# Channel attention: another split of four PSUM banks among the turned probabilities, the mixed output and the turned rows

### What does this kernel compute?

```python
xn  = instance_norm(x)                        # per row of x, 256 elements
cn  = instance_norm(ctx)
n   = Wn @ xn + bn;  m = Wm @ cn + bm         # "mn", 64 x 256
l   = Wl @ ctx                                # "ml" (its bias is added after the mixing)
p   = softmax(n.T @ m, axis=-1)               # "scores", "p": 256 x 256 per batch entry
o   = l @ p.T + bl                            # "pT", then "mo"
x   = x + (Wo @ o + bo)                       # "out"
```

### Which lines change?

The turned probabilities go to bank 2 of both PSUM tensors (those of the first half), the mixed output with the output projection to bank 3 of the second tensor, the turned rows to bank 3 of the first. The first turning of probabilities waits for `s_acc` 2, the first mixing for `s_acc` 4. Four matmuls without use of their result (`warm(4)`, in slot 3, 128x512 each) are taken out.

```diff
@@ inorm_tensor
     def turn_probs(i):
         pe.wait_ge(*done["p"].at(i))
         if i == 0:
-            pe.wait_ge(m.s_acc, 4)
+            pe.wait_ge(m.s_acc, 2)
         if i >= 1:
             pe.wait_ge(*done["pT1"].at(i - 1))
         for b in range(2):
             for s in range(2):
                 for c in range(2):
-                    last = pe.transpose(m.pT_ps[:, b, s * D + c * P:s * D + (c + 1) * P],
+                    last = pe.transpose(m.pT_ps[b][:, s * D + c * P:s * D + (c + 1) * P],
                                         m.p1[i % 2][:, 2 * b + c, s * P:(s + 1) * P], m.ident[:, :])
...
     def mix(i):
         a = i % 2
         pe.wait_ge(*done["ml"].at(i))
+        if i == 0:
+            pe.wait_ge(m.s_acc, 4)
         if i >= 1:
             pe.wait_ge(*done["x"].at(i - 1))
...
-    def warm(n):
-        keep_warm(pe, m.n_ps, m.h_parts[0][:, 0, 0:512], n)
-
...
         turn(slot - 5)
-        if slot == 3:
-            warm(4)
         scores(slot - 1)
@@ inorm_scalar, turn_probs
-            act.activation(m.p1T[i % 2][:, b, :], m.pT_ps[:, b, :], ACT.Copy).then_inc(*done[f"pT{b}"].did(i))
+            act.activation(m.p1T[i % 2][:, b, :], m.pT_ps[b], ACT.Copy).then_inc(*done[f"pT{b}"].did(i))
@@ build
-        m.pT_ps, m.mo_ps, m.n_ps = m.ps[0][:, 2:4, :], m.ps[1][:, 2, :], m.ps[1][:, 3, :]
+        m.pT_ps, m.mo_ps, m.n_ps = [x[:, 2, :] for x in m.ps], m.ps[1][:, 3, :], m.ps[0][:, 3, :]
```

### What does the profiler show before the change?

One profiled execution on the slowest core, in us unless ns is written; L12 is line 12 of the kernel. 1 busy time (PEld: TensorE's weight loads), 2 busy tenths in 40 slices (PEclk: granted clock), 3 DMA queues, 4 the chain that ended last, 5 costly groups with the idle time before them and its releaser, 6 DMA issues.

```text
span 976.9 us, 21455 instructions
## 1 busy us (share of the span) xinstructions
PE 939.9 (96%) x8300; PEld 791.9 (81%) x8300; DVE 590.4 (60%) x974; ACT 463.3 (47%) x1026; POOL 416.9 (43%) x572
## 2 busy tenths in 40 slices
PE   6999999988999999999999999999999999999998
PEld 4777777976789888998897888898888888678776
DVE  5899986768434443344465443344436766999883
ACT  4677875258543334233343333333332434566565
POOL 2164345858366243342257343342322862343231
PEclk9999999999999999999999999999999999999999
DMA  9100000320021111111101111111100100000000
GB/s 294 43 23 2 2 2 15 124 55 2 1 59 52 48 54 28 48 38 48 55 7 55 50 54 40 35 38 48 54 23 17 50 6 1 1 2 6 13 6 22
DMA packets 24146, 37.13 MB, mean 38 GB/s; under 512 B 4432, under 2 KB 16528, under 8 KB 23824
## 3 DMA queue, kind: packets, MB, share of 16 engines
q1 hardware_dynamic: 24080, 36.23, 12.2%
HBM read 35.17 MB, written 1.05 MB: 37 GB/s over the span
## 4 chain that ended last, share of the span: by engine, by line
PE 76%; DVE 11%; ACT 4%; issue 4%; POOL 4%; DMA 0%; SPq 0%; DVEq 0%; ACTq 0%; POOLq 0%
PE ps L1295 18%; PE ps L790 14%; PE ps L1312 9%; PE ps L1354 6%; PE ps L1965 5%; PE ps L892 4%; PE ps L1330 4%; PE ps L1340 2%; DVE sb L2493 2%; DVE sb L656 1%; PE ps L270 1%; PE ps L421 1%; PE ps L2043 1%; DVE sb L650 1%; PE ps L372 1%
## 5 line engine op out<-in xcount | busy, mean ns | idle before, releaser
L837 POOL TENSOR_TENSOR sb<-sb 128x256 fp32r<-128x256 f32 (+1 forms) x128 | 102.5, 801 | 279.2 <-DMA sb<-in_heads_a 142.6
L1295 PE MATMUL ps<-sb 128*128 128x512 f32 x768 | 187.9, 396 | 1.0 <-issue 1.0
L1295 PEld LDWEIGHTS ps<-sb 128*128 128x128 f32 x768 | 139.5, 188 | 33.1 <-ACT sb L1428 3.1
L790 PE MATMUL ps<-sb 128*128 128x256 f32 x1152 | 148.6, 286 | 0.0
L790 PEld LDWEIGHTS ps<-sb 128*128 128x128 f32 x1152 | 141.3, 191 | 2.0 <-issue 0.2
L839 POOL TENSOR_TENSOR sb<-sb 128x256 fp32r<-128x256 f32 (+1 forms) x128 | 115.3, 901 | 10.0
L1525 DVE SCALAR_TENSOR_TENSOR sb<-ps,sb 128x512 fp32r<-128x512 f32 x64 | 45.1, 746 | 96.3 <-ACT sb L1461 96.2
L1312 PE MATMUL ps<-sb 128*128 128x256 f32 x768 | 99.2, 285 | 0.4 <-DVE sb L1493 0.4
L1505 DVE TENSOR_REDUCE sb<-ps 128x8 f32<-128x520 f32 x32 | 22.4, 699 | 126.6 <-PE ps L1330 126.6
L1312 PEld LDWEIGHTS ps<-sb 128*128 128x128 f32 x768 | 95.0, 191 | 3.0 <-issue 0.9
L1428 ACT ACTIVATE sb<-ps,sb 128x512 f32<-128x512 f32 x64 | 43.8, 685 | 107.8 <-PE ps L1295 107.7
(11 more groups left out here) (221 smaller groups left out, 1663.8 us busy)
## 6 DMA issues: line engine op xcount, KB each, us to landing
sb<-in_heads_a SPq DMA_DIRECT2D x32, 386.0 KB, 3.0
sb<-in_heads_c SPq DMA_DIRECT2D x16, 256.0 KB, 3.6
sb<-in_heads_b SPq DMA_DIRECT2D x32, 128.0 KB, 3.0
sb<-in_mlp_a SPq DMA_DIRECT2D x16, 128.5 KB, 2.1
sb<-in_mlp_b SPq DMA_DIRECT2D x16, 128.0 KB, 2.2
sb<-in_w_r SPq DMA_DIRECT2D x1, 2048.0 KB, 7.7
sb<-in_encT SPq DMA_DIRECT2D x1, 1024.0 KB, 6.7
sb<-in_ctx SPq DMA_DIRECT2D x1, 1024.0 KB, 8.1
```

The costliest lines, as they stand in the source:

```text
L790: last = pe.matmul(m.acc(t), lhsT[x], rhs[w], start=opens and n == 0, stop=False, skip_group_check=True)
L837: pool.tensor_tensor(high, src, one, ALU.mult).then_inc(*G.did(name + "_high", u))
L1295: last = pe.matmul(m.ps[u][:, c, :], m.w_parts[u][w][:, (KD * q + k) * P:(KD * q + k + 1) * P], rows[x][:, k, c * 512:(c + 1) * 512], star ...
```

### What were the times without the change?

| what | value |
|---|---|
| time before, median of 3 runs | 979.11 us (977.96 to 979.2) |
| the profiled execution's own time | 978.71 us |
| its span | 976.9 us |
| granted TensorE clock, mean | 0.995 |
| PE busy | 939.9 us (96%) |
| DVE, ACT, POOL busy | 590.4, 463.3, 416.9 us |
| chain that ended last, by engine | PE 76%, DVE 11%, ACT 4%, issue 4%, POOL 4% |
| chain, line 1648 (turned probabilities) with its neighbours, window 190 to 300 us | PE ps L1634 5.0%, L1648 4.4%, L1661 4.2% |

### What was expected?

TensorE was taken to bound most of the kernel. The 3.4 us won at the seam between MLP and channel attention, cut to 2.8 by GpSimd, gave 979.1 - 2.8 = 976.3 us, between 974.9 and 978.2.

### What happened to the run time?

Run time stayed within half a per cent, down by 0.29%.

The changed kernel takes 976.19 us (median of 20 runs, 972.81 to 977.88) against 979.12 us for the kernel before (20 runs, 975.4 to 981.62). The ratio is 0.9971 with a 95% interval of 0.9963 to 0.9978, so 2.8 us less, 2.2 to 3.6 by the interval. A second set on another occasion gave 975.69 us (5 runs) against 979.01 us (9 runs), ratio 0.9963 (0.9949 to 0.9976).

A forecast was written before the change was run, and what follows sets the result against it.

The forecast's parts named there:

- The wait of 2.95 us goes: In slot 2 the first turning needs only the first half's banks, so TensorE's 2.95 us wait for VectorE's addition goes.
- ScalarE takes part of it back: After slot 2's projections ScalarE's exponentials and bias hold TensorE; next scores start at about 211.5, not 214.9: 3.4 us.
- The four useless matmuls give nothing by going: The matmuls taken out (1.18 us) lay in a gap that ended with ScalarE, and give nothing themselves.
- GpSimd cuts the gain to 2.8 us: GpSimd's slot 3 work doesn't move and had 2.83 us idle before the next tile; about 2.8 us reaches the end.
- The clock is the doubt: If TensorE's clock falls behind the remaining gap of about 2 us, slot 3 loses about 1.5 us: 977.8 us.
- The way to slower: Clock stays at half through slots 3 and 4, costing 5.4 us against 2.8: about 981.7 us; chance of slower 0.06.

### Why the time fell, and why the prediction came out right

The main cause is the wait that went. The channel attention works on its tiles of 128 rows in slots, and in the kernel before TensorE stood still for 2.95 us in slot 2, because one of the two banks into which it turns the first tile's probabilities still held the sums of the MLP's second half, which VectorE had yet to add to x. In the changed kernel both banks are of the first half, and TensorE goes on at once. With only this wait put back, and everything else as changed, the kernel took 978.81 us against 978.69 us for the kernel before (ratio 0.9999, 0.9985 to 1.0014). In the traces the stretch from tile 1's scores to tile 2's, which holds this wait, fell from 9.06 to 5.49 us. Of these 3.57 us, 1.89 are the wait's own and 1.68 are the slow TensorE clock that followed it.

The prediction, step by step:

- **The wait of 2.95 us goes, and no new one takes its place at the first mixing.** Right. The mixing starts at 212.02 us, right behind the scores.
- **ScalarE takes part of it back; the next scores start 3.4 us earlier.** Right, and nearly exact. Measured from one tile's scores to the next the stretch fell from 9.06 to 5.49 us, 3.57 us. TensorE now waits 2.02 us for ScalarE, whose exponentials start where they did (208.24 us against 208.66, which is no more than the 0.41 us that the traces differ by ahead of the change) and hold up the bias behind them.
- **The four useless matmuls give nothing by going.** Right. Put back into the changed kernel they leave the stretch at 5.49 us, and taken out of the kernel before alone they leave its time at 979.05 us against 978.69 (ratio 1.0007, 0.9991 to 1.0024).
- **GpSimd cuts the gain to 2.8 us, as it had only 2.83 us of idle time and its work ahead doesn't move.** The first half held, the cut failed. GpSimd's first power step for tile 4 did come only 3.31 us earlier (218.36 to 215.05), 2.90 without those 0.41 us. But nothing waited for it: tile 3's scores, which wait for ScalarE, were already 3.98 us earlier (220.56 to 216.58). GpSimd had 1.56 us of idle time further on, of which it used up part (0.98 us is left), and its next power step was 4.07 us earlier (224.80 to 220.73). The whole 3.57 us reached the end in the trace: from tile 2's scores on the changed kernel takes 762.05 us and the kernel before 761.97.
- **The clock is the doubt.** It was, but what the traces show is in another place. The prediction feared a fall behind the remaining gap of 2 us, at a cost of 1.5 us. Both traces of the changed kernel show 1.00 there; whether it falls in other executions stays open. What varied in the traces was the old wait. Behind its wait of 2.95 us the clock fell to half in its trace, and again with the wait put back, but in the trace with only the four matmuls taken out it held through 2.94 us of waiting. There the stretch took 7.38 us instead of 9.06. So 1.68 us of the 3.57 us is the clock's, which the prediction's 3.4 us held without saying so, and 1.89 us the wait's own. Filling the wait with twelve useless matmuls in the kernel before gave 7.39 us for the stretch and a ratio of 0.9987 (0.9976 to 0.9997), which shows the clock's part by itself.
- **The way to slower: the clock at half through two more slots, 5.4 us lost.** No run showed it. The sum doesn't come out either: two slots of TensorE work that grow from 5 to 8 us are 6 us, and the prediction doesn't say what takes off 0.6.

The Trainium skill, "TensorE: Matmul & The Clock Gate", section "Part 1: The HAM clock gate (the "warmup" mystery)", says that the array's clock is either 1.2 or 2.4 GHz and is set by how busy the array has lately been. The traces agree on the two levels: the stretches show 0.50 and 1.00. On the second part they agree only in part. With the wait filled the clock was at 1.00, but in one of three traces it was so behind the unfilled wait too.

The forecast of 976.3 us met the measured 976.19 us, but that is in part luck, as one wrong step helped. A gain of 3.57 us would give 975.5 us. Why the median of 20 runs shows 2.8 us (interval 2.2 to 3.6) stays open, and the interval itself reaches to 3.6. Executions of the kernel before in which the clock held, with only 1.89 us to be had, don't explain it: its median of 979.12 us lies above its traced execution, 978.71 us, in which the clock fell, and of 39 more runs only four were under 977 us (975.26 to 976.16 us, mean clock 0.998 or more). The changed kernel's traced execution, 974.81 us, was 1.4 us under its median. So the difference is more likely in what the changed kernel's other executions lost, perhaps to the clock behind its gap, perhaps elsewhere.

### What carries over to other kernels?

When two stages meet in the same PSUM banks, give the first output of the new stage the banks that the old stage frees first; look for the wait in slot terms, and check which engine ends the gap once the wait is gone (here ScalarE, which took back 1.05 of 2.94 us). An engine's idle time before one step bounds the gain only if the chain runs through that step: look for further idle time behind it, and for who waits for it. Where TensorE waits, here for as little as 1.8 us, read the clock behind the wait, and in more than one trace, before the wait is priced. Before two traces are compared, look for falls of the clock in places that the change doesn't touch: here one of them, at 22 us, was worth 1.6 us, more than half of the gain.

### What did the runs show of the hardware?

TensorE's clock behind nearly the same wait is not the same in every execution. After 2.95 us without a matmul it was at 0.50 to 0.54 from 210 to 212 us in two traces (eight 128x128 transposes took 1.75 and 1.89 us), and after 2.94 us it was at 1.00 in a third (1.06 us). Behind 2.02 and 2.03 us it was at 1.00 in both traces. Yet elsewhere in the same kernels shorter waits were followed by a fall: behind 1.77 or 1.78 us near 760 us in three of eight traces, and at 22 us, behind 1.91 us without a matmul, in five of eight. The fall at 22 us cost about 1.6 us, the one near 760 us nothing at the end. A single trace can thus over- or understate what such a wait costs by 1.7 us, and runs of one and the same kernel lay up to 6 us apart (975.4 to 981.62 for the kernel before).

The same VectorE multiplication (line 1519, 128x512) runs 32 times in a trace, with a median of 0.69 us. Its longest took 1.64 us in the kernel before and 1.77 us in the kernel with the wait filled, where TensorE waited 1.11 us for it. One such event is over a third of this change's gain.
